# Three last layers of a graph and expert network: norm, dispatch order, bias and affine handling of the last layer changed

## The reference, cut to what the change touches

8192 tokens of width 128 run through eight layers in turn. The diff touches the last three: a gated mixture of experts (called F in the kernel), a small dense graph convolution (G) and a mixture of experts with a layer norm of its own (H). All values are float32.

## Time and profile before

| | before |
|---|---|
| median time of 3 executions | 2402.78 us (2400.47 to 2404.68) |
| profiled execution | 2404.18 us, span 2402.4 us |
| TensorE (PE) busy | 1732.0 us, 72% |
| VectorE (DVE) busy | 1252.4 us, 52% |
| ScalarE (ACT) busy | 941.9 us, 39% |
| GpSimd (POOL) busy | 1000.0 us, 42% |
| granted TensorE clock, mean | 0.83 |

### The profile page before, as it was taken

The page is one execution under the profiler, slowest core; times in us unless marked ns, Lnnn a source line. Parts: engine busy times, 40 slices in busy tenths (PEclk is TensorE's granted clock), DMA queues, the critical chain, the costliest instruction groups (busy, mean ns, idle before and its releaser), DMA issues. The chain is left out here.

```text
span 2402.4 us, 41069 instructions
## 1 busy us (share of the span) xinstructions
PE 1732.0 (72%) x10904; PEld 1379.3 (57%) x10904; DVE 1252.4 (52%) x3737; ACT 941.9 (39%) x2446; POOL 1000.0 (42%) x1019
## 2 busy tenths in 40 slices
PE   3999960089926994999465518999994088881994
PEld 2777660067725883999243516777873077760773
DVE  5999834168967674555587422225462045610322
ACT  2444431123305431444363105666663055430551
POOL 3999703724417000111010276774236622276442
PEclk9999955589967996999686558999997579875996
DMA  9940023211125101000001214224111221121524
GB/s 210 283 105 2 2 61 97 78 44 49 53 73 177 28 21 79 2 2 2 2 1 34 65 52 130 80 79 125 48 45 44 84 81 44 40 65 61 160 69 118
DMA packets 234025, 167.80 MB, mean 70 GB/s; under 512 B 45949, under 2 KB 218682, under 8 KB 232407
## 3 DMA queue, kind: packets, MB, share of 16 engines
q1 hardware_dynamic: 210423, 115.47, 19.3%
q0 software_dynamic: 23392, 49.71, 6.2%
HBM read 91.44 MB, written 78.59 MB: 71 GB/s over the span
## 5 line engine op out<-in xcount | busy, mean ns | idle before, releaser
L2662 POOL DMA_INDIRECT dram_H_result<-Z_y,Z_place x144 | 143.7, 998 | 237.1 <-ACT Z_y L2629 211.8
L2519 POOL DMA_INDIRECT dram_F_result<-Z_y,Z_place x144 | 142.8, 992 | 163.6 <-ACT Z_y L2490 144.3
L2507 DVE TENSOR_TENSOR Z_act_h<-Z_h,psum 128x341 f32<-128x341 f32 x144 | 73.6, 511 | 197.6 <-PE psum L2435 171.7
L2289 POOL DMA_INDIRECT dram_F_rows<-Z_XM,Z_F_rows x128 | 125.4, 980 | 97.9 <-DVE Z_F_rows L2248 59.2
L786 POOL TENSOR_TENSOR all_X<-all_X,all_L_ffn_bo 128x128 f32<-128x128 f32 x64 | 29.1, 455 | 324.1 <-DVE D_lnb L120 324.1
L2648 DVE TENSOR_TENSOR Z_h<-psum,Hw_b_up 128x256 f32<-128x256 f32 x144 | 54.8, 420 | 182.6 <-PE psum L2568 180.3
L2289 POOL DMA_INDIRECT dram_H_rows<-Z_XM,Z_H_rows x128 | 124.1, 969 | 39.0 <-issue 38.4
L116 DVE BATCH_NORM_STATS2 all_STATS<-all_X 128x6 f32<-128x128 f32 x512 | 120.4, 284 | 36.4 <-DVE all_X L409 10.3
L1805 POOL DMA_INDIRECT dram_B_result<-B_y,B_place x80 | 78.9, 986 | 131.2 <-DVE B_y L1792 89.7
L2558 PE MATMUL psum<-all_ident,Z_xt 128*128 128x128 f32 x144 | 32.2, 309 | 133.3 <-DMA Z_xt<-dram_H_rows 133.3
L351 POOL TENSOR_TENSOR A_k_wide<-A_qk,A_head_of 128x1024 f32<-128x1024 f32 x64 | 121.5, 1898 | 7.8 <-ACT A_qk L309 2.8
(11 more groups left out here) (419 smaller groups left out, 5067.5 us busy)
## 6 DMA issues: line engine op xcount, KB each, us to landing
dram_F_rows<-all_blank SPq DMA_DIRECT2D x1, 9504.0 KB, 56.3
dram_H_rows<-all_blank SPq DMA_DIRECT2D x1, 9504.0 KB, 78.0
Z_xt<-dram_F_rows SPq DMA_DIRECT2D x72, 132.0 KB
Z_xt<-dram_H_rows SPq DMA_DIRECT2D x72, 132.0 KB, 2.3
D_w<-in_L_ffn_Wr POOLq DMA_DIRECT2D x8, 1024.0 KB, 5.3
Z_part<-dram_F_result SPq DMA_DIRECT2D x32, 256.0 KB, 3.6
Z_part<-dram_H_result SPq DMA_DIRECT2D x32, 256.0 KB, 3.8
dram_B_rows<-all_blank SPq DMA_DIRECT2D x1, 5200.0 KB, 31.4
```

The source lines that it names most:

```text
L2289: pool.indirect_dma_start(self.rows.rearrange("n c -> (n c)").unsqueeze(1), bass.IndirectOffsetOnAxis(ap=self.ROWS[:, t, k:k + 1], axis=0) ...
L2507: dve.tensor_tensor(self.act_h[t % 2], self.h[t % 2], self.pGate[:, 0:m.hidden], ALU.mult).then_inc(self.act_ready, 1)
L2519: pool.indirect_dma_start(self.result, bass.IndirectOffsetOnAxis(ap=self.place[v][:, t % 2:t % 2 + 1], axis=0), self.y[u][:, t % 2, :], No ...
L2662: pool.indirect_dma_start(self.result, bass.IndirectOffsetOnAxis(ap=self.place[v][:, i:i + 1], axis=0), self.y[u][:, i, :], None, bounds_c ...
```

```diff
+PIECES = ((0, 16), (16, 16), (32, 16), (48, 16))
+PIECE_GROUPS = 16 // GT
...
-class HalfNorm:
+class PieceNorm:
...
-    def dve(self, dve, h, stats_ready):
-        t0, n = HALVES[h]
+    def dve(self, dve, q, stats_ready):
+        t0, n = PIECES[q]
         dve.wait_ge(stats_ready, (t0 + n) // 2)
...
         def normalise(g):
             if g == g0:
                 dve.wait_ge(self.loaded, self.loads)
                 if xm_free is not None:
                     xm_free(dve, h)
+                if self.affine:
+                    dve.memset(self.XM[:, t0:t0 + n, X0:X0 + 1], 1.0).then_inc(self.ln_ready, 1)
+            c = 1 if self.affine else 0
             for j in range(GT):
                 t = g * GT + j
-                last = normalise_tile(dve, self.XM[:, t, X0:X0 + D], self.X, self.MEAN, self.R, t)
-            last.then_inc(self.ln_chain if self.affine else self.ln_ready, 1)
-
-        def scale(g):
-            xn = self.XM[:, g * GT:(g + 1) * GT, X0:X0 + D]
-            dve.wait_ge(self.ln_chain, g * 2 + 1)
-            dve.tensor_tensor(xn, xn, bcast(self.gamma[:, :].unsqueeze(1), [P, GT, D]), ALU.mult).then_inc(self.ln_chain, 1)
-
-        def offset(g):
-            xn = self.XM[:, g * GT:(g + 1) * GT, X0:X0 + D]
-            dve.wait_ge(self.ln_chain, g * 2 + 2)
-            dve.tensor_tensor(xn, xn, bcast(self.beta[:, :].unsqueeze(1), [P, GT, D]), ALU.add).then_inc(self.ln_ready, 1)
+                last = dve.tensor_scalar(self.XM[:, t, X0 + c:X0 + D], self.X[:, t, c:D], self.MEAN[:, t:t + 1],
+                                         self.R[:, t:t + 1], ALU.subtract, ALU.mult)
+            last.then_inc(self.ln_ready, 1)
...
+class FoldedAffine:
...
+        for q in range(self.PARTS + 1):
+            w, row = ((self.part(self.w_up, q), self.part(self.first_row, q)) if q < self.PARTS
+                      else (logits.gate[:, :], logits.gate_b[:, :]))
+            self.bank.wait_written(dve, ("fold", q))
+            link(dve.tensor_scalar(w, w, gamma, None, ALU.mult))
+            yield
+            link(dve.scalar_tensor_tensor(w, row, self.minus[:, 0:1], w, ALU.mult, ALU.add))
+            dve.tensor_tensor(w[0:1, :], row[0:1, :], self.bank.bank[0:1, 0:w.shape[1]], ALU.add).then_inc(self.bank.read, 1)
+            self.bank.wait_read(dve, ("fold", q))
+            dve.sem_inc(self.ready, 1)
+            yield
...
 class GeluRun(ExpertRun):
...
         def down(p):
             pe.wait_ge(self.hT_ready, p + 1)
             if p >= 1:
-                pe.wait_ge(self.y_ready, p)
+                pe.wait_ge(self.down_read, p)
             for i in range(2):
                 e = experts.of(2 * p + i, 1)
                 for c, (f0, nf) in enumerate(m.chunks):
-                    nc.tensor.matmul(self.pY[:, i * D:(i + 1) * D], self.hT[p % 2][:, i, c, :],
-                                     self.w_down[:, bass.ds(e, 1), c, :].rearrange("p o d -> p (o d)"),
-                                     start=(c == 0), stop=False)
-                last = nc.tensor.matmul(self.pY[:, i * D:(i + 1) * D], self.ones[0:1, :],
-                                        self.b_down[0:1, bass.ds(e, 1), :].rearrange("p o f -> p (o f)"),
-                                        start=False, stop=True)
+                    last = nc.tensor.matmul(self.pY[:, i * D:(i + 1) * D], self.hT[p % 2][:, i, c, :],
+                                            self.w_down[:, bass.ds(e, 1), c, :].rearrange("p o d -> p (o d)"),
+                                            start=(c == 0), stop=(c == C - 1))
             last.then_inc(self.down_done, 1)
 
-        return phases(None, turn, None, up, None, None, turn_h, None, down)
+        return phases(None, turn, None, up, None, turn_h, None, down)
...
         def gelu(p):
-            act.wait_ge(self.h_ready, p + 1)
+            act.wait_ge(self.up_done, p + 1)
             if p >= 2:
                 act.wait_ge(self.h_turned, p - 1)
-            nc.scalar.activation(self.act_h[p % 2], self.h[p % 2], ACT.Gelu).then_inc(self.act_ready, 1)
+            nc.scalar.activation(self.act_h[p % 2], self.pUp[p % 2][:, :].rearrange("p (i f) -> p i f", i=2),
+                                 ACT.Gelu).then_inc(self.act_ready, 1)
...
-        def finish(p):
-            u = p % self.SLOTS
-            self.slot_free(act, p)
-            act.wait_ge(self.down_done, p + 1)
-            for i in range(2):
-                last = nc.scalar.activation(self.y[u][:, i, :], self.pY[:, i * D:(i + 1) * D], ACT.Copy,
-                                            scale=self.weight[u][:, i:i + 1])
-            last.then_inc(self.y_ready, 1)
-
-        return phases(None, None, turn, None, None, gelu, None, turn_h, None, finish)
+        return phases(None, None, turn, None, gelu, None, turn_h)
 
     def dve(self, dve):
-        m = self.m
         experts = TileExperts(dve, self.TILE_E, self.route.routed)
 
-        def activate(p):
+        def tails(p):
             if p == 0:
                 dve.wait_ge(self.loaded, self.n_loads)
             self.tails(dve, p)
-            dve.wait_ge(self.up_done, p + 1)
-            if p >= 2:
-                dve.wait_ge(self.act_ready, p - 1)
+
+        def finish(p):
+            u = p % self.SLOTS
+            self.slot_free(dve, p)
+            dve.wait_ge(self.down_done, p + 1)
             for i in range(2):
-                e = experts.of(2 * p + i, 0)
-                last = dve.tensor_tensor(self.h[p % 2][:, i, :], self.pUp[:, i * m.hidden:(i + 1) * m.hidden],
-                                         self.b_up[:, bass.ds(e, 1), :].rearrange("p o f -> p (o f)"), ALU.add)
-            last.then_inc(self.h_ready, 1)
-
-        return phases(None, None, None, None, activate)
+                e = experts.of(2 * p + i, 1)
+                last = dve.tensor_tensor(self.yc[p % 2][:, i, :], self.pY[:, i * D:(i + 1) * D],
+                                         self.b_down[:, bass.ds(e, 1), :].rearrange("p o f -> p (o f)"), ALU.add)
+            last.then_inc(self.down_read, 1)
+            dve.wait_ge(self.down_read, p + 1)
+            for i in range(2):
+                last = dve.tensor_scalar(self.y[u][:, i, :], self.yc[p % 2][:, i, :], self.weight[u][:, i:i + 1], None,
+                                         ALU.mult)
+            last.then_inc(self.y_ready, 1)
+
+        return phases(None, None, None, None, tails, None, None, None, finish)
...
+    def pool(self, pool, h):
+        def add_both(g):
+            u = g % self.PARTS
+            pool.wait_ge(self.part_in[u], 32 * (g // self.PARTS + 1))
+            first, second = (self.part[u][:, k, :, :] for k in range(2))
+            pool.tensor_tensor(first, first, second, ALU.add).then_inc(self.both_ready, 1)
+
+        return phases(None, add_both)
+
     def dve(self, dve, h):
-        def add_first(g):
+        def add(g):
             u = g % self.PARTS
-            dve.wait_ge(self.part_in[u], 32 * (g // self.PARTS + 1))
-            dve.tensor_tensor(group(self.X, g), group(self.X, g), self.part[u][:, 0, :, :], ALU.add).then_inc(self.half_done, 1)
-
-        def add_second(g):
-            u = g % self.PARTS
-            dve.wait_ge(self.half_done, g + 1)
-            dve.tensor_tensor(group(self.X, g), group(self.X, g), self.part[u][:, 1, :, :], ALU.add).then_inc(self.x_done, 1)
+            dve.wait_ge(self.both_ready, g + 1)
+            dve.tensor_tensor(group(self.X, g), group(self.X, g), self.part[u][:, 0, :, :], ALU.add).then_inc(self.x_done, 1)
...
-    f, w = 2.35, 2.8
+    f, w = 2.3, 2.6
...
+    def run(name, offsets, first, last, start, end):
+
+        plan.pipeline(name, first, last - first, start, (end - start) / max(last - first, 1), offsets)
...
+    def middle(h, start):
+
+        plan.pipeline(f"cF{h}", first_group(h), groups[h], start, 2.5, added)
+        pieces = groups[h] // PIECE_GROUPS
+        at = start + 2.5 * (PIECE_GROUPS - 1) + added[-1] + 2.7
+        done = 0
+        for i in range(pieces):
+            q, g = first_group(h) // PIECE_GROUPS + i, first_group(h) + i * PIECE_GROUPS
+            plan.chain(f"nG{q}", PieceNorm.STEPS, at - 2.5, at)
+            plan.pipeline(f"gG{h}", g, PIECE_GROUPS, at, 3.8, convolved)
+            at += 3.8 * PIECE_GROUPS
+            normed = at + 11
+            plan.chain(f"nH{q}", PieceNorm.STEPS, normed - 2.5, normed)
+            plan.pipeline(f"lH{h}", g, PIECE_GROUPS, normed, 2.2, logits)
+            done = normed + 2.2 * PIECE_GROUPS + 3
+        plan.chain(f"rH{h}", Route.STEPS, done, done + 18)
+        return done + 18
...
-    def middle(h, start):
-
-        plan.pipeline(f"cF{h}", first_group(h), groups[h], start, 4.0, added)
-        at = start + 4.0 * groups[h] + 6
-        plan.chain(f"nG{h}", HalfNorm.STEPS, at, at + 3)
-        plan.pipeline(f"gG{h}", first_group(h), groups[h], at + 3, 4.8, convolved)
-        at += 3 + 4.8 * groups[h] + 10
-        plan.chain(f"nH{h}", HalfNorm.STEPS, at, at + 4)
```

(121 more changed lines are left out.)

231 lines of the change are left out of this document (118 added, 113 removed).

## The result

The changed kernel takes 2428.38 us (2426.82 to 2432.04, 4 executions) against 2401.77 us of the kernel before, timed beside it: a ratio of 1.0111, 95% interval 1.0094 to 1.0129, so about 27 us slower. The profiled execution has a span of 2427.0 us against 2402.4 us.

What follows compares the result with a forecast made beforehand. It took TensorE to bound the expert stages and GpSimd the dispatches. Gains of 65 + 30 + 6 + 10 less 13 given back (about 10 lower clock, 3 tail) made 98 us: 2305 us, between 2268 and 2350.

Steps and rivals of the forecast that it cites:

- the rate of F's tiles: F's expert tiles: 2.27 us of TensorE work each, used to count the work placed beside the first dispatch.
- a too tight plan: Norm pieces and routing: TensorE, waiting in order, stalls 60 us in each half; about 2430 us; chance of slower 0.04.
- The gain of sending ahead: F beside the first dispatch: idle time falls from about 83 us to about 53, 30 us gained.
- the 18 assumed: First dispatch: 10 placed F tiles plus 8 held by the ring of results, 41 us of TensorE work.
- The bias matmuls: H's one-row bias matmuls: removing them frees 71 us of TensorE over 72 pairs, 65 us of it counted.
- the second dispatch: H's dispatch: about 7 pairs, 20 us, run beside it against today's thinned pairs; near 6 us gained.
- the shorter middle: Half where middle and pairs overlap: earlier norms and two fewer VectorE passes per H group gain 10 us.
- The tail: End of the kernel: a GpSimd add replaces a VectorE one of 690 ns, giving back 3 us.

Runs made afterwards that it cites:

- the kernel with F and H in order: The changed kernel with later steps of F's tiles and H's pairs placed in units of tiles and pairs: 2367.21 us, ratio 0.9883 to the kernel before.
- the changed code on the old timetable: The changed kernel's code on the timetable of the kernel before, no tile held back: 2419.91 us, ratio 1.0104 to the kernel before.

## Why the prediction was wrong

The main cause of the slowdown: the change lengthened F, whose work it leaves alone, by 85.1 us (47.3 in its first half, 37.8 in its second), and H's gain of 60.5 us did not cover that. Two causes of it were shown by undoing each alone: the order of TensorE's steps in F, and a load that the change adds.

**The order of TensorE's steps, taken as unchanged.** The prediction kept the rate of F's tiles, 2.27 us, in every stretch and put nothing down as a loss for F. This step failed. The timetable now spaces them at 2.43 us and, beside the graph convolution, at 4 us, while the steps of a tile stay at offsets written for 2.3 us. That moves a tile's up matmul to right behind the transposes of h, so TensorE waits for ScalarE's copy of x in almost each tile: 21.4 us in 62 waits in the first half, 2.84 us a tile instead of 2.26. With the offsets of the first stretch scaled to its spacing the waits fell to 1.9 us, F's first half became 22.6 us shorter, and the kernel took 2404.38 us, a ratio to the kernel before of 1.0043 instead of 1.0111. With all of F placed in units of tiles F's second half became another 22.4 us shorter and the kernel took 2370.66 us, 1.2% faster than the kernel before. So order alone turns the result from slower to faster. The prediction did name a too tight plan as the strongest way to a slower kernel, at 2430 us, but gave it to 60 us of waits for norm and routing in each half. In F's second half TensorE's listed waits for norm, graph convolution and routing come to 7.5 us, those for ScalarE's copies of x and h inside the expert tiles to 51.7 us. That its number lies close to the 2428.38 us measured is luck.

**A load that was not costed.** The folding of the affine part copies one weight row to 127 partitions, in the middle of F's tile loads on the same queue. The prediction had no term for it. Its 127 packets went one after another in 44 us, some 23 GB/s; in the kernel with F and H in order tile loads behind it landed after 27.7 us; and TensorE stood still for 20.4 us in the change (27.1 us in the changed code on the old timetable). Split into loads to 15 and 112 partitions, the same bytes cost TensorE no wait, F's first half became 23.3 us shorter, and the ratio to the kernel before fell from 1.0111 to 1.0036. The Trainium skill, "DMA: Bandwidth & Descriptors", section "Why a DMA increments its semaphore by 16 and not by 1", says that a transfer is spread over the largest number up to 16 of engines that divides its slowest dimension, and gives one engine for 127 partitions. By that rule, this load runs on one engine; the trace agrees with its 23 GB/s, though no run here shows which engines moved it.

**The gain of sending ahead, put at 30 us for the first dispatch.** The dispatch did start early relative to F's tiles, and in the kernel with F and H in order TensorE did 234 matmuls, 16.7 tiles at 14, beside it, near the 18 assumed. What failed is the rest of that sum. The part ahead of it, in which combine, graph convolution, norm and routing are mixed in, was assumed full and had 26.5 us of idle time where there were 6.5 before. And TensorE was busy 17 us longer for nearly the same matmuls, at a granted clock of 0.94 and 0.76 where most of them had run at 0.99; how much of the 17 us is the clock was not separated. F's second half took 306.0 us against 300.4. From F's first tile to the first load of H it was 496 us against 467, of which 24.9 us were the wait for the load: no gain even without that wait. In the change as measured F's second half took 338.2 us.

**The bias matmuls, put at 65 us.** Left out of the kernel before, alone, they gave 51 us. The mechanism was right, its size a quarter too large: they had kept TensorE busy for 76.5 us, but in H's first half other waits took part of their place (for ScalarE's copy of x 32.9 us instead of 17.7), and of their 41.1 us there 23.8 were gained. H as a whole gained 60.5 us in the change, against the 81 us (65 + 6 + 10) that the bias, the second dispatch and the shorter middle had been put at.

**The tail, put at 3 us.** From the last result write to the end the change took 36.7 us, before 30.6 us: 6 us. The add on GpSimd took longer than the 0.69 us of VectorE; that it is what lengthened the tail was not tried alone (groups by line from 2265 to the end: busy us, mean ns, then idle time before):

```profile
L2784 POOL TENSOR_TENSOR Z_part<-Z_part 128x512 f32<-128x512 f32 x16 | 20.6, 1287 | 17.2 <-DMA Z_part<-dram_H_result 17.2
```

What stays open: of the 85.1 us that F lost, the two mendings of the order gave back 22.6 and 22.4 us and that of the load 23.3, each in the stretch where it acts; the other 17 us have no experiment. The changed code on the old timetable gained only 25 us in H, not the 48 us that the kernel before gained there by losing the bias row. Which of its other parts (GpSimd adds, VectorE's finish, smaller norm pieces, the offsets chosen for that run) takes the difference was not tried. Nor was the kernel with both the order and the load mended. The two mendings need not add up: in the one profile with the load split F's second half took 16 us more than in the change, at a lower clock.

## What to carry to other kernels

In a fixed software pipeline the offsets of a stage belong to its spacing: slowing the spacing by 6% without scaling them moved the up matmul ahead of the down projection on TensorE and cost 0.6 us in each tile. Place the steps in units of tiles and map those to time. And cost every load that a change adds, also one off the path: look at how many partitions it goes to, and at which loads stand behind it on its queue. When work is moved beside an idle stretch, ask what is left to fill the stretch that it came from.

## What was not expected of the hardware

- A copy of one row of 8192 bytes to 127 partitions took 44 us, one packet of 0.31 us after another, some 23 GB/s, and loads behind it landed after 27.7 us. As 15 and 112 partitions its packets started within 0.4 and 3.7 us, and TensorE waited for no load behind it.
- The granted clock may give back a mended wait: with a wait of 20.4 us of TensorE removed, F's second half took 354.3 us instead of 338.2 in the one profile, its clock 0.50 instead of 0.60 from 1850 to 1900. Executions of that kernel at a mean clock of 0.836 to 0.838 took 2402 to 2408 us, those at 0.823 to 0.831 took 2414 to 2431 us.
- Beside a dispatch of 95.3 us, 232 matmuls with 26 short waits for copies among them ran at a granted clock of 0.64 and kept TensorE busy for 69.0 us; 236 matmuls with four long waits ran at 0.76 and took 46.0 us.
- A GpSimd add of 128x512 float32 took 1287 ns, where VectorE took 690 ns for the same shape.
